# Two layers of conditioned linear attention: statistics of x moved to the end of a step, output bias behind the roots

### Which function is being tuned?

```python
xn = layernorm(x) * g + b
q, k, v = xn @ Wq + bq, xn @ Wk + bk, xn @ Wv + bv      # k masked by -inf or -1e6, v masked by 0
q = softmax(q over a head's channels); k = softmax(k over the tokens)
attn = einsum("bhse,bhsd->bhed", k, v)
y = einsum("bhtd,bhed->bhte", q, attn)
scale, shift = split(silu(emb) @ W_emb + b_emb)
h = layernorm(y) * (1 + scale) + shift
out = x + silu(h) @ W_out + b_out
```

### Which lines change?

SyncE issues the load of x of unit u + 2 behind the transposes of x and the first of h, not at the start of the step. VectorE takes the statistics of x of unit u + 2 between and behind the output sums at the end of step u, instead of those of unit u + 1 at the start; step 1 takes those of unit 2 at its start. In layer 0 the check for an all-masked row (`all_masked`) moves from behind output tile 2 to behind `attn_lo` of the next step. GpSimd's four `residual` operations move from the start of the step to places between and behind the roots, the last behind `h_lo(0)`. No operation is added or removed.

```diff
--- before.py
+++ after.py
@@ -387,8 +387,6 @@
                     store_film_rows(0)
                     load_film_rows(0, *A)
                     return
-                if N2:
-                    load_x(u + 2, side, *N2)
                 if N:
                     x_move(u + 1, 0, 1 - side)
                     x_move(u + 1, 1, 1 - side)
@@ -412,6 +410,8 @@
                     return
                 if Bu:
                     h_move(v, 0)
+                if N2:
+                    load_x(u + 2, side, *N2)
                 query_move(u, 0)
                 key_move(u, 0)
                 if Bu:
@@ -584,21 +584,33 @@
                         pool.wait_ge(s_bo, 16 * 2)
                     elif not reused(u, 2):
                         pool.wait_ge(pe_film, 3)
-                    for t in range(NT):
-                        residual(u, side, t)
+
                 if N:
                     x_std(u + 1)
                 if Bu:
                     y_std(0)
                 if A and Bu:
                     value_scales()
-                for t in range(NT):
-                    if N:
-                        x_lo(u + 1, t)
-                    if Bu and t < 3:
-                        y_std(t + 1)
-                if Bu:
-                    h_lo(0)
+                if N:
+                    x_lo(u + 1, 0)
+                y_std(1)
+                if N:
+                    x_lo(u + 1, 1)
+                if A:
+                    residual(u, side, 0)
+                y_std(2)
+                if A:
+                    residual(u, side, 1)
+                if N:
+                    x_lo(u + 1, 2)
+                y_std(3)
+                if A:
+                    residual(u, side, 2)
+                if N:
+                    x_lo(u + 1, 3)
+                h_lo(0)
+                if A:
+                    residual(u, side, 3)
                 if A:
                     query_norm(0)
                     query_lo(0)
@@ -1115,7 +1127,7 @@
                 dve.wait_ge(dve_kb1, b + 1)
                 ts(nan0[:, 1:2], nan0[:, 0:1], 10.0, 0.0, ALU.mult, ALU.mult).then_inc(dve_kb, 1)
 
-            def step(u, side, A, Bu, N, extra={}):
+            def step(u, side, A, Bu, N, N2, extra={}):
                 v = u - 1
                 order = MIXED if Bu else PLAIN
 
@@ -1275,20 +1287,15 @@
                     output_constant(0)
                     return
 
-                also("start")
-                if N:
-                    x_stats(u + 1, 1 - side, 0)
-                    x_stats(u + 1, 1 - side, 1)
+                if not reused(u, 2):
+                    for t in range(NT):
+                        x_stats(2, 0, t)
+                    x_mean(2)
                 if A:
                     key_max(0)
-                if N:
-                    x_stats(u + 1, 1 - side, 2)
-                    x_stats(u + 1, 1 - side, 3)
-                if N:
-                    x_aggregate(u + 1)
                 attn_lo()
-                if N:
-                    x_variance(u + 1)
+                if A and A[0] == 0 and reused(u, 2):
+                    all_masked(u, u)
                 if A:
                     key_max(1)
                 also("key1")
@@ -1374,8 +1381,8 @@
 
                 def written(t):
                     output(t)
-                    if N and N[0] == 0 and t == 2:
-                        all_masked(u + 1, u + 1)
+                    if N2 and t:
+                        x_stats(u + 2, side, t - 1)
 
                 written(0)
                 if A:
@@ -1387,6 +1394,9 @@
                 written(2)
                 also("written2")
                 written(3)
+                if N2:
+                    x_stats(u + 2, side, 3)
+                    x_mean(u + 2)
 
             def norm_vectors(L):
 
@@ -1471,7 +1481,8 @@
                 output_constant(1)
 
             def plain_step(u, extra={}):
-                step(u, u % 2, unit(u) if u < 2 * B else None, unit(u - 1) if u else None, unit(u + 1) if u < 2 * B - 1 else None, extra)
+                step(u, u % 2, unit(u) if u < 2 * B else None, unit(u - 1) if u else None, unit(u + 1) if u < 2 * B - 1 else None,
+                     unit(u + 2) if u < 2 * B - 2 else None, extra)
 
             extras = {4: {"written2": lambda: film_read(1, 0)}, 5: {"written1": film_first, "written2": film_second},
                       6: {"key1": lambda: film_scale(1)}, 7: {"written2": second_norm},
@@ -1483,8 +1494,8 @@
             for u in range(18):
                 plain_step(u, extras.get(u, {}))
             with dve.Fori(9, 15) as i:
-                step(2 * i, 0, (1, 2 * i - 16), (1, 2 * i - 17), (1, 2 * i - 15))
-                step(2 * i + 1, 1, (1, 2 * i - 15), (1, 2 * i - 16), (1, 2 * i - 14))
+                step(2 * i, 0, (1, 2 * i - 16), (1, 2 * i - 17), (1, 2 * i - 15), (1, 2 * i - 14))
+                step(2 * i + 1, 1, (1, 2 * i - 15), (1, 2 * i - 16), (1, 2 * i - 14), (1, 2 * i - 13))
             for u in range(30, 32):
                 plain_step(u)
```

### What did one profiled run look like?

How to read it: one execution, slowest core, us unless ns; L and a number is a source line. 1 busy time by engine, 2 the same in 40 slices (tenths; PEclk the granted TensorE clock), 3 DMA queues, 4 the chain that set the end, 5 groups by cost and what they waited for, 6 DMA issues and landing times.

```text
span 1616.4 us, 29082 instructions
## 1 busy us (share of the span) xinstructions
PE 1570.9 (97%) x9442; PEld 796.3 (49%) x9442; DVE 1362.5 (84%) x2588; ACT 815.9 (50%) x1460; POOL 1055.3 (65%) x1089
## 2 busy tenths in 40 slices
PE   7899999999999999999999999999999999999998
PEld 3445444555444554455544455455455555545554
DVE  6988787798888889898879887888888888888876
ACT  4664445444454444655546544445555544455532
POOL 3676666567665566667776766666776667667644
PEclk9999999999999999999999999999999999999999
DMA  9546887578765567656768575767666666766556
GB/s 294 113 110 154 206 176 153 117 177 210 146 134 126 144 150 150 134 141 141 160 163 169 112 157 147 159 141 171 137 147 151 156 162 149 149 151 142 122 113 143
DMA packets 598655, 245.66 MB, mean 152 GB/s; under 512 B 544822, under 2 KB 553030, under 8 KB 598556
## 3 DMA queue, kind: packets, MB, share of 16 engines
q1 hardware_dynamic: 591756, 234.98, 64.9%
q10 hardware_dynamic: 6800, 9.44, 1.8%
HBM read 76.44 MB, written 33.69 MB: 68 GB/s over the span
## 4 chain that ended last, share of the span: by engine, by line
PE 64%; DVE 14%; POOL 7%; issue 5%; DMA 5%; SPq 3%; ACT 2%; DVEq 0%; POOLq 0%; ACTq 0%
PE ps L1566 54%; PE ps L1613 4%; PE ps L1633 4%; DVE yh L1152 2%; POOL qf L481 2%; POOL xr L481 1%; POOL qhl L481 1%; DMA hT<-hhl 1%; DMA x_mid<-xr 1%; DVE yh L1210 1%; SPq L309 1%; DVE khl L1218 1%; DVE ybs L1133 1%; PE ps L1538 1%; POOL hhl L481 1%
## 5 line engine op out<-in xcount | busy, mean ns | idle before, releaser
L1566 PE MATMUL ps<-wsp,xT 128*128 128x512 f16 x3072 | 676.9, 379 | 10.6 <-DVE qf L1183 6.0
L1566 PEld LDWEIGHTS ps<-wsp,xT 128*128 128x128 f16 x3072 | 295.8, 98 | 366.4 <-DVE qf L1183 13.8
L1566 PE MATMUL ps<-xT,wsp 128*128 128x512 f16 x1536 | 353.8, 380 | 2.7 <-DMA xT<-khl 2.7
L1566 PE MATMUL ps<-wsp,hT 128*128 128x512 f16 x1536 | 340.3, 379 | 8.1 <-DMA hT<-hhl 7.2
L481 POOL TENSOR_TENSOR xr<-xin,bo 128x512 f32<-128x512 f32 x128 | 159.9, 1281 | 161.0 <-DMA out<-xr 81.4
L481 POOL TENSOR_TENSOR xh<-xh 128x512 f16<-128x512 f32 x126 | 149.6, 1187 | 147.8 <-ACT xh L697 146.9
L1566 PEld LDWEIGHTS ps<-wsp,hT 128*128 128x128 f16 x1536 | 148.5, 98 | 193.9 <-DMA hT<-hhl 18.2
L705 ACT ACTIVATE kf<-kf,nkmax 128x512 f32<-128x512 f32 x128 | 91.6, 716 | 295.1 <-DVE nkmax L1128 295.0
L1566 PEld LDWEIGHTS ps<-xT,wsp 128*128 128x128 f16 x1536 | 146.6, 98 | 163.0 <-issue 5.6
L481 POOL TENSOR_TENSOR qhl<-qf,qhl 128x512 f16<-128x512 f32 x126 | 149.6, 1187 | 95.1 <-ACT qhl L765 95.1
L481 POOL TENSOR_TENSOR qf<-qf,rq 128x512 f32<-128x512 f32 x128 | 181.2, 1415 | 36.8 <-DVE rq L1198 36.8
(11 more groups left out here) (149 smaller groups left out, 2011.4 us busy)
## 6 DMA issues: line engine op xcount, KB each, us to landing
gb<-film_rows SPq DMA_DIRECT2D x32, 512.0 KB, 4.6
x_mid<-xr SPq DMA_DIRECT2D x64, 256.0 KB, 5.0
xin<-x_mid SPq DMA_DIRECT2D x16, 1024.0 KB, 5.4
out<-xr SPq DMA_DIRECT2D x64, 256.0 KB, 4.5
xin<-in_x SPq DMA_DIRECT2D x15, 1024.0 KB, 5.3
madd<-in_mask_BxS_ik SPq DMA_DIRECT2D x16, 256.0 KB, 3.6
wsp<-in_L_cond_W_emb ACTq DMA_DIRECT2D x4, 1024.0 KB, 5.7
madd<-in_mask_BxSx_fk SPq DMA_DIRECT2D x16, 256.0 KB, 3.4
```

Of the source, the lines that this page charges most:

```text
L1566: last = mm(ps[:, into, :], stationary(a, k), moving(b, k), start=(n == 0), stop=(n == 11))
```

### How fast was the old version?

| what | value |
|---|---|
| median of 3 runs | 1620.52 us (1616.17 to 1620.58) |
| the profiled execution's own time | 1618.59 us |
| its span | 1616.4 us |
| TensorE matmuls busy | 1570.9 us, 97% |
| VectorE busy | 1362.5 us, 84% |
| GpSimd busy | 1055.3 us, 65% |
| ScalarE busy | 815.9 us, 50% |
| granted TensorE clock, mean | 0.999 |
| 0 to 100 us: TensorE busy | 85.8 us |
| VectorE `film_b` (L1152), x128 | mean 1037 ns; 0.74 us where it runs alone |
| TensorE `ys` (L1633): idle before it, released by "issue" | 10.3 us |

### What did the forecast say?

The prediction took TensorE to bound the kernel. It summed 3 us won at the layer switch and 4 us from L1633's waits, against 1 us more for hT, to 6 us less: 1614 us, range 1603 to 1626.

### Did it help?

The edit cost 0.52% of the run time.

The changed kernel takes 1628.34 us, the median of 9 runs (1622.49 to 1637.19), beside 1620.52 us of 9 runs of the kernel before (1616.17 to 1623.85). The ratio is 1.0052, with a 95% interval of 1.0028 to 1.0076: slower by half a per cent, where 1614 us was forecast. The profiled execution took 1630.99 us and has a span of 1629.1 us, 12.7 us more than before.

A forecast was written before the change was run, and what follows sets the result against it.

The forecast's parts named there:

- That TensorE bounds the kernel, and only the stretch ahead of the loop can win: Whole kernel: TensorE is 100.00 us busy of 100 in the second layer's loop; at most some 20 us winnable before it.
- The forecast gains: Before the loop: VectorE's waits for madd (16.2 us) and yr_std (13.6 us) go; TensorE wins 4 us, the switch 3 us.
- That moving the statistics buys nothing by itself: VectorE's step start: x's statistics, two times 1.28 us per step, stand where VectorE waits for keys anyway; moving them wins nothing.
- The step that failed: SyncE's load of x, moved into mid-step: the prediction gave this move no term and no size.
- The term that was too small: TensorE's waits for hT, 4.5 us in the window: bias beside film and silu, query_norm 1.3 us later, adds 1 us.
- No term for the clock: TensorE's clock behind its waits: the prediction claimed nothing about it and gave no size.
- The rival named for the slower end: Full loop: GpSimd's four bias tiles delay queries and hT, 0.4 us in each of 32 steps, about 1633 us; slower: chance 0.17.

### Why was the prediction wrong?

The measured time is 1628.3 us against 1620.5 before; 1614 was forecast, with a range of 1603 to 1626. The main cause is the 1 MB load of x that the change moves from the start of the step into its middle: moved alone it cost 25 us, and cut to a quarter of its bytes in the changed kernel it gave 9.6 us back.

- **That TensorE bounds the kernel, and only the stretch ahead of the loop can win: right.** The loop's steps were at 46.80 us with no idle time and could only get longer.
- **The forecast gains came, on two engines.** The prediction expected the mask check behind attn_lo to remove VectorE's waits for the mask (madd) and to shorten TensorE's wait before the y products, and the bias behind the roots to remove VectorE's wait for the root of y's variance (yr_std). From 400 to 1500 us the first wait vanished, TensorE's before the y products fell from 6.6 to 1.6 us, and that for yr_std from 13.6 to 1.1 us. Over the whole span the y wait fell from 10.3 to 7.2 us, where 4 us had been put in the sum; 2.5 of what is left is a new wait in step 1, behind the statistics of x. Steps 16 and 17 at the layer switch got 4.4 us shorter where 3 us had been estimated.
- **That moving the statistics buys nothing by itself: open.** With VectorE's part of the change alone, statistics and mask check together, the kernel took 1614.75 us against 1621.01, ratio 0.9961 (0.9948 to 0.9974). The two were not run apart. The forecast counted 4 us for the y products here and won 6.3; that this is close to the 6 us forecast for the whole change is luck, as 3 of those were to come from the bias at the switch, which this kernel does not move.
- **The step that failed: the move of the load had no term in the sum.** It was described as part of the change and never priced. The 1 MB load now runs while SyncE transposes queries, keys and h. The first key transpose behind it is held, and the next transpose of h waits behind that one in program order. Moved alone, the load made the kernel before 25 us slower (1646.26 us against 1621.01, ratio 1.016, 1.0142 to 1.0178). In the full change, cutting it to 256 KB and nothing else brought 1628.3 us down to 1618.8, ratio 0.9984 to the kernel before. In steps 2, 3, 4, 6 and 15, in which ScalarE loads a 1 MB weight at the same time, the key transpose grew from 1.9 to 2.5 us to 4.2 to 4.65 us.
- **The term that was too small: 1 us for a later transposed h (hT).** TensorE's waits for it from 400 to 1500 us rose from 4.5 to 9.6 us, in the whole span from 7.2 to 15.4 us; with a quarter of the load they are 9.4 us. The estimate counted only the bias tile in front of the query factors, which does move the key transposes 1.0 us later in the loop.
- **No term for the clock.** Behind TensorE's longest waits the granted clock fell to half, 1.2 of 2.4 GHz, for a stretch. Its waits of 3.16 us (step 6) and 3.42 us (step 15), and two of 2.35 and 2.53 us in steps 0 and 1, were each followed by such a stretch that cost 1.7 us, in all 6.7 of the 12.7 us between the two profiled spans. So a late transfer can be paid once as waiting and again as slow matmuls. But not all four are the load's: step 0 runs the same code in both kernels, and the wait and the stretch in step 1 come with VectorE's part alone too. With a quarter of the load the wait in step 6 is 2.2 us and its stretch is gone, while that in step 15 stays, behind a wait of 2.4 us. Before, only a wait at 25 us, which the changed kernel has too, and the program's end had such a stretch.
- **The rival named for the slower end, that GpSimd's bias tiles stretch the whole loop by 0.4 us a step: a small part.** The bias tiles do run beside VectorE's silu products (L1210 before, L1222 after), which went from 955 to 1223 ns, while film_b fell from 1037 to 969 ns:

```profile
L1210 DVE SCALAR_TENSOR_TENSOR yh<-th,yh 128x512 f32<-128x512 f32 x128 | 119.7, 955 | 0.1
...
L1222 DVE SCALAR_TENSOR_TENSOR yh<-th,yh 128x512 f32<-128x512 f32 x128 | 154.1, 1223 | 0.1
```

The silu products are as long (1226 ns) with a quarter of the load, where the kernel beats the one before, so they are not the main loss. The twelve loop steps and the one behind them took 2.6 us more in all, 0.2 us a step, and the tail another 2.6 us. With the bias back in front and the rest of the change kept the kernel took 1634.9 us, some 7 us more than with the bias moved. A reading of the timelines, not shown by a run of its own: the bias tile in front of the query factors makes the key transposes start 3.8 us behind the load in the loop instead of 2.5, so that they overlap it less (1.4 to 2.0 us against some 3.0). With the load in mid-step but VectorE's part left out, GpSimd waits 100.5 us for the variance and the bias's new place buys nothing (1646.3 us against 1646.3).

Which queue issues the load hardly matters. Issued by ScalarE, less than 1 us earlier against the key transposes, it gave 1628.2 us and key transposes of 3.6 to 4.4 us in the same five steps. The Trainium skill, in "DMA: Bandwidth & Descriptors", section "Issuing engines are not separate DMA queues", says that DMAs from ScalarE, SyncE and GpSimd run on the same 16 DMA engines and interleave, and that another issuing engine saves only the time of issuing. By that rule the other queue should win next to nothing here, and the runs agree: 1628.2 against 1628.3 us. Whether the transposes are held by the engines' bandwidth or by the making of their descriptors was not tried.

The parts do not add up singly. Moving the load costs 25 us in the kernel before and 20 us on top of VectorE's part (1634.9 us against 1614.75); in the full change, taking three quarters of its bytes away gives 9.6 us back. Moving the statistics and the mask check takes work from in front of attn_lo, where a late VectorE would otherwise hand the delay on: TensorE's wait before the y products is 18.6 us with the load moved alone and 7.8 us with VectorE's part moved as well. VectorE's part and the bias together, with the load left at the step's start, were not run; whether the bias's new place is worth keeping there stays open.

### What carries over to other kernels?

A transfer is also an operation of the change: price where its bytes move and what transfers with a deadline stand behind it or beside it, even when its own landing is far from critical. Here the load had 10 us to spare even in its new place (issued at 25.8 us of step 22, landing some 5.6 us later, first read at 41.9 us), and yet moving it into the stretch of dense transposes cost more than the reordering of three engines gained. When a change bundles moves on several engines, undo them one by one: the win of VectorE's part alone (statistics and mask check), 0.4%, was hidden under the loss of the load.

### What did the hardware show that was not expected?

- A key transpose that takes 1.23 to 1.3 us by itself takes 1.9 to 2.5 us beside a 1 MB weight load. In the loop it takes some 3.0 us when 1 MB of x is issued some 2.5 us ahead of it, 1.4 to 2.0 us when that is 3.5 to 3.8 us ahead, and 1.23 us when ScalarE issues it 4.6 us ahead. Beside both loads it takes 4.2 to 4.65 us (3.6 to 4.4 us with x issued by ScalarE), and 1.9 to 3.3 us with 256 KB of x beside the weight. In the steps ahead of the loop the load of x alone can cost as much: 4.3 us in step 5 and 4.0 us in step 8 when it was the only thing moved.
- Waits of 2 to 3 us of TensorE are not all alike. The one of 2.23 us in step 6 before was followed by full clock, the one of 3.16 us at the same place after by a stretch at half clock, so that step 6 grew by 4.5 us for a wait 0.9 us longer and waits for hT of 1.5 us. Length alone does not tell: with VectorE's part alone, waits of 2.35 us (at 56 us) and 2.36 us (at 346 us) were followed by full clock and one of 2.33 us (at 69 us) by half.
